# Residual and value matmuls in 64x64 quadrants, transposes in the query bank, last layer stored by field

## The diff under test

- The residual was one 128x128 matmul of 416 columns with a block-diagonal weight. It is now four 64x64 matmuls of 208 columns, one in each quadrant of the array, issued directly behind the projections. The chunk's 16 pairs are split in two halves r, each with its own PSUM bank; for r = 1 the two examples of a pair change places in the partitions.
- The values were four 128x128 matmuls of 128 columns. They are now sixteen 64x64 matmuls of 64 columns over the four quadrants, into two banks.
- `v_ps` and `o_ps` have two banks each. For that the transposes write to the query bank (`t_ps = q_ps`) and wait until query and keys of the slot's projection have been copied out; the next projection waits until the transposes' result has been copied. The last layers `f_ps` move into `d_ps`.
- The last layer's output `x_end` is stored by field, so that its 26 matmuls read 128 adjacent columns.
- GpSimd's copies into `x_dnn` take two chunks at a time; ScalarE copies the transposes' result before the relu instead of behind it; second-layer product in slot 1 instead of 0.

```diff
-L2_SLOT, ATT_SLOT, FINAL_SLOT, SIGMOID_SLOT = 0, 2, 3, 4
+L2_SLOT, ATT_SLOT, FINAL_SLOT, SIGMOID_SLOT = 1, 2, 3, 4
...
-        x_end = sb("x_end", [PE_ROWS, PAIRS, FIELDS])
+        x_end = sb("x_end", [PE_ROWS, FIELDS, PAIRS])
...
+        q_ps, k_ps, s_ps, d_ps = (bank(n) for n in ("q_ps", "k_ps", "s_ps", "d_ps"))
+        v_ps, o_ps = (ctx.enter_context(nc.psum_tensor(n, [PE_ROWS, 2, 512], fp32)) for n in ("v_ps", "o_ps"))
+        t_ps = q_ps
...
+        def side(pairs, r):
+            return pairs[:, r * (CHUNK // 2):(r + 1) * (CHUNK // 2), 0:FIELDS]
...
-            def embed(it, c):
+            def embed(it, c, evicted):
+                wait(pe, qk_ready, evicted)
                 wait(pe, gathered[c], (it + 1) * (16 * 2 * (GROUP_TILES[c + 1] - GROUP_TILES[c])))
...
                     wait(pe, qk_ready, n)
                     wait(pe, k_rest_ready, n)
+                    for i, c0 in embedded(it, s - 1):
+                        wait(pe, x0_ready, i * CHUNKS + (c0 + 1))
...
+                u, n, there = unit(it, s)
+                if there:
+                    l, c = divmod(u, CHUNKS)
+                    wait(pe, x_ready, n)
+                    pe.sem_inc(pe_cleared, 1)
+                    for r in range(2):
+                        for e in range(2):
+                            rows_of = halves[e ^ r]
+                            pe.matmul(o_ps[halves[e], r, 0:SIDE], w_qkrv[rows_of, l, 2, :], side(source(l, c)[rows_of, :, :], r),
+                                      start=True, stop=False, skip_group_check=True)
...
                     wait(pe, v_ready, n)
+                    pe.sem_inc(pe_cleared, 1)
                     for g in range(QUADS):
-                        last = pe.matmul(v_ps[:, g * PE_ROWS:(g + 1) * PE_ROWS], src[:, 4 * g:4 * g + 4, :],
-                                         w_att[:, l, 0, :], start=True, stop=True)
+                        for j in range(2):
+                            for e in range(2):
+                                n2 = 4 * g + 2 * (j ^ e)
+                                last = pe.matmul(v_ps[halves[j ^ e], e, g * EMB:(g + 1) * EMB], src[halves[e], n2:n2 + 2, :],
+                                                 w_qkrv[halves[e], l, 3, :], start=True, stop=True)
...
-                    wait(pe, x_ready, n)
-                    pe.matmul(o_ps[:, 0:COLS], w_att[:, l, 1, :], source(l, c)[:, :, 0:FIELDS], start=True, stop=False,
-                              skip_group_check=True)
...
-                        last = pe.matmul(f_ps[FP * j:FP * j + FP, EXAMPLES:EXAMPLES + PAIRS], ow_att_sb[:, f, :], x_end[:, :, f],
+                        last = pe.matmul(d_ps[FP * j:FP * j + FP, EXAMPLES:EXAMPLES + PAIRS], ow_att_sb[:, f, :], x_end[:, f, :],
...
                 for i, c in embedded(it, s):
-                    embed(i, c)
+                    embed(i, c, unit(it, s + PROJ)[1] + 1)
...
-                            last = pe.matmul(o_ps[FP * b:FP * b + FP, g * QCOLS:(g + 1) * QCOLS],
-                                             v_sb[u % VSLOTS][:, g, HD * b:HD * b + HD],
-                                             pt_bd[u % BDSLOTS][:, :, g * BLOCKS + b, 0:FIELDS], start=False, stop=True,
+                            r, q = divmod(g, QUADS // 2)
+                            of = b ^ (HEADS * r)
+                            last = pe.matmul(o_ps[FP * b:FP * b + FP, r, q * QCOLS:(q + 1) * QCOLS],
+                                             v_sb[u % VSLOTS][:, g, HD * of:HD * of + HD],
+                                             pt_bd[u % BDSLOTS][:, :, g * BLOCKS + of, 0:FIELDS], start=False, stop=True,
...
-                        to = x_end[:, c * CHUNK:(c + 1) * CHUNK, :]
-                    act.activation(to, o_ps[:, 0:COLS].rearrange("p (n f) -> p n f", f=FIELDS), ACT.Relu).then_inc(x_ready, 1)
+                        to = x_end[:, :, c * CHUNK:(c + 1) * CHUNK].rearrange("p f n -> p n f")
+                    act.activation(to.rearrange("p (r n) f -> p r n f", r=2),
+                                   o_ps[:, :, 0:SIDE].rearrange("p r (n f) -> p r n f", f=FIELDS), ACT.Relu).then_inc(x_ready, 1)
```

More of the change, by code:

```diff
@@ L24 @@
 TOKENS = PAIRS * FIELDS
+SIDE = COLS // 2
 CYCLE = PE_ROWS * FIELDS // 256
@@ L63, in sem @@
             return ctx.enter_context(nc.semaphore(name))
-        w_att = sb("w_att", [PE_ROWS, LAYERS, 2, PE_ROWS])
-        w_qk = sb("w_qk", [PE_ROWS, LAYERS, PE_ROWS])
+        w_qkrv = sb("w_qkrv", [PE_ROWS, LAYERS, 4, EMB])
         w1_emb = sb("w1_emb", [PE_ROWS, TWINS, HIDDEN1])
@@ L77, in interacting_attention_recommender @@
         lb_sb = sb("lb_sb", [2, 1])
-        pick = sb("pick", [PE_ROWS, 2])
+        pick = sb("pick", [PE_ROWS, 2, 2])
         ident = sb("ident", [PE_ROWS, PE_ROWS])
@@ L108, in interacting_attention_recommender @@
         result = sb("result", [2, PAIRS])
-        q_ps, k_ps, v_ps, s_ps, o_ps, t_ps, d_ps, f_ps = (
-            bank(n) for n in ("q_ps", "k_ps", "v_ps", "s_ps", "o_ps", "t_ps", "d_ps", "f_ps"))
+        q_ps, k_ps, s_ps, d_ps = (bank(n) for n in ("q_ps", "k_ps", "s_ps", "d_ps"))
+        v_ps, o_ps = (ctx.enter_context(nc.psum_tensor(n, [PE_ROWS, 2, 512], fp32)) for n in ("v_ps", "o_ps"))
+        t_ps = q_ps
+        main_at = EXAMPLES + PAIRS
         w_zeroed = sem("w_zeroed")
@@ L206, in _ @@
             for half in halves:
[L207 to L212, removed]
+                for kind, w in enumerate((wq, wk, wr, wv)):
+                    sp.dma_start(w_qkrv[half, :, kind, :], w.rearrange("l f o -> f l o")).then_inc(att_w_loaded, 16)
+            sp.wait_ge(w_zeroed, 2)
             for e, half in enumerate(halves):
@@ L253, in _ @@
         def _(pool):
-            pool.memset(w_att[:, :, :, :], 0.0).then_inc(w_zeroed, 1)
             pool.memset(ow_dnn_sb[:, :, :], 0.0).then_inc(w_zeroed, 1)
@@ L267, in twins_of @@
                 pool.sem_inc(cleared, 1)
-                for c in range(CHUNKS):
-                    wait(pool, x0_ready, it * CHUNKS + (c + 1))
+                for c in range(0, CHUNKS, 2):
+                    wait(pool, x0_ready, it * CHUNKS + (c + 2))
                     pool.sem_inc(cleared, 1)
                     for e in range(2):
-                        twins = x0[halves[e], c, :, 0:FIELDS].rearrange("p n (i t) -> p t i n", t=2)
+                        twins = x0[halves[e], c:c + 2, :, 0:FIELDS].rearrange("p c n (i t) -> p t i (c n)", t=2)
                         for t in range(2):
-                            pool.tensor_copy(x_dnn[halves[t], :, e, c, :], twins[:, t, :, :]).then_inc(x_dnn_ready, 1)
-                            pool.wait_ge(x_dnn_ready, it * CHUNKS * 4 + (4 * c + 2 * e + t + 1))
+                            pool.tensor_copy(x_dnn[halves[t], :, e, c:c + 2, :].rearrange("p i c n -> p i (c n)"),
+                                             twins[:, t, :, :]).then_inc(x_dnn_ready, 1)
+                            pool.wait_ge(x_dnn_ready, it * CHUNKS * 2 + (2 * c + 2 * e + t + 1))
                             pool.sem_inc(cleared, 1)
@@ L340, in slot @@
                     for e in range(2):
-                        pe.matmul(q_ps[halves[e], 0:COLS], w_qk[halves[e], l, 0:EMB], src[halves[e], :, 0:FIELDS],
+                        pe.matmul(q_ps[halves[e], 0:COLS], w_qkrv[halves[e], l, 0, :], src[halves[e], :, 0:FIELDS],
                                   start=True, stop=True)
-                        last = pe.matmul(k_ps[halves[e], 0:COLS], w_qk[halves[1 - e], l, EMB:], src[halves[1 - e], :, 0:FIELDS],
+                        last = pe.matmul(k_ps[halves[e], 0:COLS], w_qkrv[halves[1 - e], l, 1, :], src[halves[1 - e], :, 0:FIELDS],
                                          start=True, stop=True)
                     last.then_inc(qk_done, 1)
+                u, n, there = unit(it, s)
[8 more added lines that the diff above has]
+                                      start=True, stop=False, skip_group_check=True)
                 u, n, there = unit(it, s + VALUE)
@@ L352, in slot @@
                     wait(pe, v_ready, n)
+                    pe.sem_inc(pe_cleared, 1)
                     for g in range(QUADS):
-                        last = pe.matmul(v_ps[:, g * PE_ROWS:(g + 1) * PE_ROWS], src[:, 4 * g:4 * g + 4, :],
-                                         w_att[:, l, 0, :], start=True, stop=True)
-                    last.then_inc(v_done, 1)
-                u, n, there = unit(it, s)
-                if there:
-                    l, c = divmod(u, CHUNKS)
-                    wait(pe, x_ready, n)
-                    pe.matmul(o_ps[:, 0:COLS], w_att[:, l, 1, :], source(l, c)[:, :, 0:FIELDS], start=True, stop=False,
-                              skip_group_check=True)
+                        for j in range(2):
[3 more added lines that the diff above has]
+                                                 w_qkrv[halves[e], l, 3, :], start=True, stop=True)
+                    last.then_inc(v_done, 1)
                 u = s % UNITS
```

(43 more changed lines are left out.)

## What the kernel has to compute

```python
for l in range(3):                      # 2 heads of 32
    q, k, v = split_heads(att @ Wq[l]), split_heads(att @ Wk[l]), split_heads(att @ Wv[l])
    out = softmax(einsum('hbik,hbjk->hbij', q, k)) @ v          # 26 x 26 scores
    att = relu(merge_heads(out) + att @ Wres[l])
h = relu(relu(concat(dense, emb) @ dnn_W1 + b1) @ dnn_W2 + b2)
y = sigmoid(relu(X @ lin_W + lin_b) + concat(att, h) @ out_W)
```

## Where the time went without the edit

| | |
|---|---|
| time, median of 3 | 8073.05 us |
| the profiled execution: time, span | 8071.57 us, 8069.8 us |
| granted TensorE clock, mean | 0.994 of full speed |
| TensorE matmul busy | 7925.1 us (98%) |
| TensorE weight load busy | 5495.3 us (68%) |
| ScalarE busy | 5808.6 us (72%) |
| VectorE busy | 5682.0 us (70%) |
| GpSimd busy | 4368.9 us (54%) |
| values `v_ps`, mean of one record | 289 ns, 12288 records |
| residual `o_ps` (L364), mean of one record | 516 ns, 3072 records |
| last layer `f_ps` (L407), mean of one record | 440 ns, 3328 records |

### Profiler output for the unedited kernel

The page is one execution under the profiler, slowest core; times in us unless marked ns, Lnnn a source line. Parts: engine busy times, 40 slices in busy tenths (PEclk is TensorE's granted clock), DMA queues, the critical chain, the costliest instruction groups (busy, mean ns, idle before and its releaser), DMA issues.

```text
span 8069.8 us, 338688 instructions
## 1 busy us (share of the span) xinstructions
PE 7925.1 (98%) x135808; PEld 5495.3 (68%) x135808; DVE 5682.0 (70%) x10961; ACT 5808.6 (72%) x11649; POOL 4368.9 (54%) x5449
## 2 busy tenths in 40 slices
PE   7999999999999999999999999999999999999999
PEld 4666666666666666666666666666666666666666
DVE  5677677776777676767777677767676777767776
ACT  5677777777777677777777777767777777777776
POOL 7555555555555555555555555555555555555550
PEclk9999999999999999999999999999999999999999
DMA  3222222222222222222222222222222222222222
GB/s 76 64 69 68 65 69 66 68 68 64 70 67 68 66 67 69 67 65 68 68 67 69 64 69 67 67 65 68 68 68 65 68 67 67 69 64 70 67 67 52
DMA packets 411303, 540.48 MB, mean 67 GB/s; under 512 B 155241, under 2 KB 159798, under 8 KB 409654
## 3 DMA queue, kind: packets, MB, share of 16 engines
q1 hardware_dynamic: 303286, 409.64, 18.6%
q0 software_dynamic: 106496, 109.26, 7.7%
HBM read 115.58 MB, written 0.07 MB: 14 GB/s over the span
## 4 chain that ended last, share of the span: by engine, by line
PE 97%; issue 1%; POOL 1%; DMA 0%; ACT 0%; DVE 0%; POOLq 0%; SPq 0%; DVEq 0%
PE v_ps L354 21%; PE s_ps L433 16%; PE q_ps L341 16%; PE o_ps L445 14%; PE o_ps L364 13%; PE d_ps L383 9%; PE t_ps L317 3%; PE f_ps L407 3%; POOL rows L293 1%; PE d_ps L386 1%; PE f_ps L398 1%; PE k_ps L343 1%; PE f_ps L418 0%; PE f_ps L416 0%; PE f_ps L414 0%
## 5 line engine op out<-in xcount | busy, mean ns | idle before, releaser
L293 POOL DMA_INDIRECT rows<-in_table,idx_now x3328 | 3167.0, 952 | 2945.6 <-PE t_ps L317 2029.7
L575 DVE TENSOR_REDUCE row_max<-s_ps 128x16 f32<-128x416 f32 x1536 | 908.0, 591 | 2158.4 <-PE s_ps L433 2114.7
L473 ACT ACTIVATE k_bd<-k_ps 32x416 f32<-32x416 f32 x4608 | 2341.8, 508 | 53.7
L354 PEld LDWEIGHTS v_ps<-w_att,x 128*128 128x128 f32 x12288 | 1493.9, 192 | 1014.8 <-issue 1014.8
L354 PE MATMUL v_ps<-w_att,x 128*128 128x128 f32 x12288 | 1789.6, 289 | 8.1 <-issue 8.1
L274 POOL COPY x_dnn<-x 64x208 f32<-64x208 f32 x2048 | 1182.3, 577 | 606.0 <-POOL x_dnn L274 397.1
L341 PE MATMUL q_ps<-x,w_qk 64*64 64x416 f32 x6144 | 1426.2, 537 | 58.6 <-issue 58.4
L433 PE MATMUL s_ps<-k_bd,q_sb 128*32 128x104 f32 x49152 | 1446.7, 256 | 0.0
L433 PEld LDWEIGHTS s_ps<-k_bd,q_sb 128*32 128x32 f32 x49152 | 1089.4, 109 | 516.1 <-issue 495.6
L343 PE MATMUL k_ps<-x,w_qk 64*64 64x416 f32 x6144 | 1426.6, 537 | 0.0
L445 PE MATMUL o_ps<-pt_bd,v_sb 128*32 128x104 f32 x49152 | 1398.0, 252 | 0.0
(11 more groups left out here) (50 smaller groups left out, 5109.6 us busy)
## 6 DMA issues: line engine op xcount, KB each, us to landing
pt_bd<-pt_sb SPq DMA_DIRECT2D x6144, 64.0 KB
rows<-in_table,idx_now POOLq DMA_INDIRECT x3328
x_all<-in_xt SPq DMA_DIRECT2D x64, 39.0 KB
idx_all<-in_idx SPq DMA_DIRECT2D x1, 1664.0 KB, 7.6
w_emb<-in_w SPq DMA_DIRECT2D x2, 832.0 KB
out<-result SPq DMA_DIRECT2D x64, 1.0 KB
w_sb<-in_w SPq DMA_DIRECT2D x1, 128.0 KB
w_qk<-in_wq SPq DMA_DIRECT2D x2, 48.0 KB, 6.3
```

The costliest lines, as they stand in the source:

```text
L293: pool.indirect_dma_start(out=rows[:, g, halves[e]], out_offset=None, in_=table, in_offset=bass.IndirectOffsetOnAxis(ap=idx_now[:, at:at + ...
L354: last = pe.matmul(v_ps[:, g * PE_ROWS:(g + 1) * PE_ROWS], src[:, 4 * g:4 * g + 4, :], w_att[:, l, 0, :], start=True, stop=True)
L473: last = act.activation(to, keys, ACT.Copy)
```

## A guess before measuring

The prediction took TensorE's matmul work to bound the kernel: 1270 us gross saving, to about 6800, then 310, 230 and 60 us given back, sum 7400 us. Range 7150 to 7700.

## Measured

The kernel now needs 5.2% less time.

The changed kernel takes 7651.14 us (median of 4 runs, 7645.54 to 7663.5), against 8073.02 us before: a ratio of 0.9479, 95% interval 0.9463 to 0.9496. 422 us are gone; the prediction said 673.

A forecast was written before the change was run, and what follows sets the result against it.

The forecast's parts named there:

- TensorE bounds the kernel: Where the change acts, nearly the whole chain of waits was taken to be matmul work on TensorE.
- The residual halves: Residual as four 208-column quarters: about half of its 0.68 us a unit, saving 0.34 us a unit or 520 us.
- The values go to 0.70 us: Values in quadrants: from 1.10 to 0.70 us a unit despite four times the weight loads, saving 610 us.
- the feared serial weight loads: Strongest way to be slower: 32 quadrant weight loads run one after another, values take 2.0 us, kernel about 8700 us.
- Reading the last layer by field saves 140 us: The last layer's 26 matmuls, 240 us, read fields in a row instead of at a stride: perhaps 140 us saved.
- The transposes wait for the key copies: Transposes wait for ScalarE's query and three key copies: 0.5 us in 448 slots, 1.3 us in 64, 310 us lost.
- the 0.5 us forecast for the other slots: TensorE's wait before the transposes in the 448 slots with dense products, where it arrives after about 2.7 us.
- Slots without transposes go at ScalarE's and VectorE's 3.75 us: In 576 slots without dense products or transposes, TensorE needs 3.4 us, ScalarE and VectorE 3.75: 0.4 us each, 230 us lost.
- the gross saving: TensorE time removed by residual (520 us), values (610 us) and last layer (140 us): 1270 us, to about 6800.
- the losses, sized at 600 us: Time given back: transposes' wait 310 us, slots without dense products or transposes 230 us, small waits 60 us.

## Review

### Why the forecast held, and which terms were off

The main cause of the measured 422 us: residual and values in 64x64 quadrants take 0.97 us of TensorE a slot instead of 1.69 to 1.78. With both put back to 128x128 and all else as changed the kernel took 8197.5 us instead of 7651.1, so the quadrants bring 546 us, and the rest of the change, counted without them, costs 124 us. The rest is not all ballast: the transposes had to move into the query bank to free the second banks.

- *TensorE bounds the kernel.* Right before (97% of the chain of waits), and no longer after (74%, and 91% busy instead of 98%). That is why a gross saving of 1200 to 1340 us on TensorE became 422.
- *The residual halves, 520 us.* Right as matmul time: 0.70 to 0.79 us before, 0.37 after. Put back alone it cost 427 us.
- *The values go to 0.70 us, 610 us.* The saving is right, 0.39 us a slot or 600 us (0.99 to 0.60), and the feared serial weight loads did not come: 32 records in 0.60 us are 19 ns each. The two parts are not independent, which the forecast left out: residual and values together take 0.97 us in quadrants, 1.51 with the values alone put back, 1.52 with the residual alone, 1.70 with both. With either alone put back, work in quadrants borders on whole-array work between residual and values (residual 0.90 us instead of 0.81 with the values whole too; 0.52 instead of 0.37). The Trainium skill says, in TensorEngine Tiling (Array Packing), Key Properties, that changing the tiling mode drains TensorE. The traces agree, with 0.09 and 0.15 us a change. The changed kernel itself pays for one: the dense products, which follow the values, take 0.10 us longer than before, 94 us in all. With the values alone put back the kernel took 307 us more.
- *Reading the last layer by field saves 140 us.* This step failed. It priced the reads and left out the store. TensorE's 26 matmuls did fall from 241.7 to 123.0 us busy in all. But ScalarE's relu into `x_end`, which now stores elements 512 bytes apart, went from 517 to 898 ns, and the next residual in the same banks waits for it (161.0 us in the trace). With `x_end` by pair again the kernel was 36 us faster, though the slot of the last layer then took 1.28 us an iteration more, 82 us. On top of a shorter wait of the transposes it was another 113 us (7543.1 to 7430.5). So the store cost some 120 to 195 us. That the new place of the residual, directly behind the projections, is what lays the store bare is argued from one slot (before, 1.19 us passed between relu and residual), not shown.
- *The transposes wait for the key copies, 310 us.* The mechanism is right, 1.3 us in slot 9 as forecast; of the 0.5 us forecast for the other slots, slot 11 had all and slots 13 and 15 had 0.2 to 0.3; in the third layer's slots the wait for the store came first and hid it. With a wait for the query copy only, the kernel took 7543.1 us: 108 us, and 184 us (7614.7 to 7430.5) once `x_end`'s store no longer stood in front of it.
- *Slots without transposes go at ScalarE's and VectorE's 3.75 us, 230 us.* Mis-sized, and the mechanism right in part. Slots 0 to 8 kept 3.3 us an iteration of some 8 to 9 (nine times 0.78 to 0.87, and 1.3 of the last layer): about 350 us were lost there. TensorE does wait for VectorE there: it stood idle for 174 us (22 before) ahead of projections that began 0.10 us after VectorE's copy of the fourth key block. But this is no even 0.4 us a slot: 138 us of it lie at the end of one slot, behind the final sigmoid (64 us less without its addition and reciprocal). Behind this idle time TensorE's granted clock fell from 2.4 to 1.2 GHz in 36 of 64 iterations (in 8 before), which made the next slot 4.90 us long instead of 3.91. Where GpSimd's longer copies run, VectorE is slower too; with short copies the kernel took 29 us less, but the clock fell in only 6 iterations then, which alone could account for it. Taking 0.35 to 0.45 us a slot off both engines gave back only 0.9 us an iteration in these slots: the idle time behind VectorE fell to 101 us, and pauses of TensorE inside groups of matmuls, where it waits for nothing that the program asks for, grew from 69 to 144. What these pauses are is open.

In sum, the gross saving was about as forecast (1270 us; 1280 to 1420 with the 82 us of the last layer), and the losses, sized at 600 us, came to 860 to 1000. So the kernel took 250 us more than the forecast 7400. It stayed within the range by 49 us of its upper end, 7700: the forecast did not name the slower store, the passage between shapes and the lower clock, and that they still fitted into its range is luck.

### What to carry to other kernels

When a kernel that one engine bounds for 97% gets that engine's work cut by a sixth, price every wait that this engine never had to make, above all for buffers that now are shared or drained later: here a wait for the one copy that frees the bank, instead of for the last of four, together with the old layout of one store, was worth another 221 us. A layout has a reader and a writer; count both, and ask which of them has a waiter behind it. Put work of one array shape side by side, since each change of shape cost TensorE about 0.1 us here. Test two cures together when the waits lie in the same slot: the first hides the second. And look at the granted clock behind a stall before you put a gain down to the stall alone.

### What the runs showed of the hardware that was not expected

- ScalarE takes 898 ns instead of 517 for 128x416 fp32 elements from PSUM when it stores them at a stride of 512 bytes instead of side by side.
- VectorE's multiplication into `p_sb`, with both inputs in SBUF, takes 593 ns in the mean, but 930 where one of GpSimd's 64x416 copies overlaps it in time (666 with the 64x208 copies before). The reduction (591 ns) and the subtraction that reads PSUM (551 ns) take the same with and without. The Trainium skill says, in SBUF — State Buffer, Who interferes with whom, that a VectorE instruction with two SBUF inputs contends with a GpSimd instruction that reads SBUF, and a reduction never does. The traces agree, and show that a longer GpSimd copy is a longer stall for VectorE. The sigmoid's addition of 2x128 elements, with one input in SBUF, goes from 210 to 915 ns where such a copy overlaps it (561 before).
- A wait that the profile puts down to issue can be a wait for an engine: 2.34 us of issue ended 0.10 us after the VectorE copy that the projection needs, as in 54 of the 64 iterations, and went down with the work in front of that copy.
- Idle times of 2.29 to 5.02 us of TensorE stood ahead of the 36 falls of its granted clock to 1.2 GHz; the 28 other iterations kept 2.4 GHz, behind up to 3.64 us. Before the change the eight falls at this place came behind 4.35 to 4.79 us.
